# Attention 0 of a fused two-layer block: value matmuls in pairs of units, the first quad's scores begun sooner, five banks for the last scores, projections over two sets of banks

### Which function is being tuned?

```python
x = x + 0.5 * _L0_ffn_ref(_layernorm(x))        # F0a: 8 experts, top 2
x = x + _L0_attn_ref(_layernorm(x))             # A0:  the layer changed
x = x + 0.5 * _L0_ffn_ref(_layernorm(x))        # F0b
x = x + 0.5 * _L1_ffn_ref(_layernorm(x), ...)   # F1a: 16 experts, top 8
x = x + _L1_attn_ref(_layernorm(x), ...)        # A1:  one head of 128
x = x + 0.5 * _L1_ffn_ref(_layernorm(x), ...)   # F1b

def _L0_attn_ref(x, ...):                       # T = 2048, H = 16, L = 64, DH = 8
    q_lat = (x @ Wq_down).reshape(b, t, H, L)   # k_lat and v_lat alike
    q = concat(q_lat @ Wq_up_c, rope(q_lat @ Wq_up_e))   # 4 + 4 channels; k alike
    v = v_lat @ Wv_up
    scores = where(causal, q @ k.T / sqrt(DH), -inf)
    y = softmax(scores) @ v
    return y @ Wc
```

### What does the change do?

- **Pairs.** Value matmuls of two units are issued one after the other, up to three units behind the scores. A second buffer of exponentials (`probx`) holds the two extra units. It lies over the last two experts of W0, which are therefore copied to memory during F0a and read back before F0b needs them.
- **First quad.** The scores of quad 0, groups 0 to 2, start at place 30 (before 76.2) and are spread up to place 151.9, where they ended before.
- **Last scores.** In quad 3, group 3, the scores rotate over five banks (4, 5, 6, 0, 1), and the other users keep banks 2 and 3.
- **Projections.** The groups alternate between banks 0 to 3 and 4 to 7; the normalised input of groups 1 and 2 is transposed during group 0 and that of group 3 during group 1, and the statistics of group 3 have a chain of their own.

The declarations of the new semaphores are left out of the diff.

```diff
--- before.py
+++ after.py
@@ -33,6 +33,7 @@
 GT = GW // P
+LENT = 2
 E0, HID, CH = 8, 512, 4
@@ -79,6 +80,7 @@
         cwd0 = nc.dram_tensor("cwd0", (2, E0, GW), F32).ap()
+        w0d = nc.dram_tensor("w0d", (P, LENT, 4, HID), F32).ap()
         cwd1 = nc.dram_tensor("cwd1", (2, E1, GW), F32).ap()
@@ -140,6 +142,9 @@
             tabq = sb("tabq", [P, 2, 2 * P], F32, s)
+        with ExitStack() as s:
+            sb("w0_kept", [P, (E0 - LENT) * 4 * HID], F32, s)
+            probx = sb("probx", [P, 8, GW], F32, s)
         sb("region_a", [P, A_SIZE])
@@ -429,6 +437,19 @@
+        def apart_dve_stats(dve, n, g, xsem, xcount):
+
+            wait(dve, xsem, xcount)
+            for t in range(GT):
+                nc.vector.bn_stats(bst[:, GT + t, :], x[:, ds(g * GT + t, 1), :]).then_inc(lna_step, 1)
+            yield
+            dve.wait_ge(lna_step, GT)
+            for t in range(GT):
+                nc.vector.bn_aggr(mv[:, GT + t, :], bst[:, GT + t, :]).then_inc(lna_step, 1)
+            yield
+            v, y, a, b = (nt[:, i, GT:2 * GT] for i in range(4))
+            yield from inverse_root(dve, lna_step, 2 * GT, v, y, a, b, mv[:, GT:2 * GT, 1])
+
         def batch_dve_stats(dve, n, layer, xsem, xcount):
@@ -447,9 +468,11 @@
-        def pre_dve_normalise(dve, n, g, layer=None):
-            t0 = 0
-            if layer is None:
+        def pre_dve_normalise(dve, n, g, layer=None, apart=False):
+            t0 = GT if apart else 0
+            if apart:
+                dve.wait_ge(lna_step, 20)
+            elif layer is None:
                 dve.wait_ge(ln_step, n * LN + 20)
@@ -457,7 +480,7 @@
                 nc.vector.tensor_scalar(xn[:, t, :], x[:, ds(g * GT + t, 1), :], mv[:, t0 + t, 0:1], nt[:, 1, t0 + t:t0 + t + 1],
-                                        ALU.subtract, ALU.mult).then_inc(ln_step, LN - 3 if layer is not None and t == 0 else 1)
+                                        ALU.subtract, ALU.mult).then_inc(ln_step, LN - 3 if (apart or layer is not None) and t == 0 else 1)
@@ -693,9 +716,12 @@
-        def f0_sp(sp, g, u, r):
+        def f0_sp(sp, g, u, r, back=False):
             f0_sp_store(sp, g, u, r)
             for q in range(E0 // CW0):
+                if back and q == 2:
+                    sp.wait_ge(pv_ps, 40 * QUADS + RING)
+                    sp.dma_start(W0[:, E0 - LENT:, :, :].bitcast(F32), w0d).then_inc(w0_back, 16)
                 f0_sp_spread(sp, u, q)
@@ -732,6 +758,8 @@
                     pe.wait_ge(w0_done, 2 * e + 2)
+                if n and first and e == E0 - LENT and "A0" in layers:
+                    pe.wait_ge(w0_back, 16)
                 for c in range(CH):
@@ -1035,39 +1063,55 @@
-        def a0_pe_project(pe, n, g, last):
+        XT_BANK = (7, 7, 6, 0)
+        TILE_ORDER = ((0, 1, 2, 3), (0, 1, 3, 2), (1, 2, 3, 0), (0, 1, 2, 3))
+
+        def a0_pe_project(pe, n, g):
             pe.wait_ge(xT_done, n + g + 1)
-            wait(pe, pj_step, 2 * g)
-            for t in range(GT):
+            wait(pe, pj_step, 2 * (g - 1))
+            for k, t in enumerate(TILE_ORDER[g]):
+                if k == GT - 1 and g in (1, 2):
+                    pe.wait_ge(xT_done, n + g + 2)
                 w = slice(g * GW + t * P, g * GW + (t + 1) * P)
-                done = split3(pe, ps[:, t, :], xT_hi[:, w], xT_lo[:, w], a0w_hi[:], a0w_lo[:])
-                if t == GT - 1:
+                done = split3(pe, ps[:, 4 * (g % 2) + t, :], xT_hi[:, w], xT_lo[:, w], a0w_hi[:], a0w_lo[:])
+                if k == GT - 1:
                     done.then_inc(pj_ps, 1)
-                if t == 0 and not last:
-                    pre_pe_xT(pe, n + g + 1)
-
-        def a0_act_project(act, n, g, last):
-            if not last:
-                pre_act_xT(act, n + g + 1, g + 1)
+                if k == 0 and g == 0:
+                    pre_pe_xT(pe, n + 1, XT_BANK[1])
+            if g == 0:
+                pre_pe_xT(pe, n + 2, XT_BANK[2])
+            if g == 1:
+                pe.wait_ge(pj_step, 2)
+                pre_pe_xT(pe, n + 3, XT_BANK[3])
+
+        def a0_act_project(act, n, g):
+            for x_g in ((1, 2), (3,), ())[g] if g < GROUPS - 1 else ():
+                pre_act_xT(act, n + x_g, x_g, XT_BANK[x_g])
+            b = 4 * (g % 2)
             act.wait_ge(pj_ps, g + 1)
-            nc.scalar.activation(val[:, tiles(g), :, 0:4], ps[:, 0:GT, 0:QKC].rearrange("p t (h k) -> p t h k", k=4), ACT.Copy).then_inc(pj_copied, 1)
-            nc.scalar.activation(v0[:, tiles(g), :, 0:DH], ps[:, 0:GT, 3 * QKC:].rearrange("p t (h k) -> p t h k", k=DH), ACT.Copy).then_inc(pj_copied, 1)
-
-        def a0_dve_project(dve, n, g, xs):
-
-            if g + 1 < GROUPS:
-                pre_dve_xT(dve, n + g + 1, g + 1)
-            if g + 2 < GROUPS:
-                pre_dve_normalise(dve, n + g + 2, g + 2)
+            nc.scalar.activation(val[:, tiles(g), :, 0:4], ps[:, b:b + GT, 0:QKC].rearrange("p t (h k) -> p t h k", k=4), ACT.Copy).then_inc(pj_copied, 1)
+            nc.scalar.activation(v0[:, tiles(g), :, 0:DH], ps[:, b:b + GT, 3 * QKC:].rearrange("p t (h k) -> p t h k", k=DH), ACT.Copy).then_inc(pj_copied, 1)
+
+        def a0_dve_project(dve, n, g, chain):
+
+            b = 4 * (g % 2)
+            if g == 0:
+                go_on(chain, 2)
+                pre_dve_xT(dve, n + 1, 1, XT_BANK[1])
+                pre_dve_normalise(dve, n + 2, 2)
+                go_on(chain, 3)
+                pre_dve_xT(dve, n + 2, 2, XT_BANK[2])
+                whole(chain)
+                pre_dve_normalise(dve, n + 3, 3, None, True)
+            if g == 1:
+                pre_dve_xT(dve, n + 3, 3, XT_BANK[3])
             dve.wait_ge(pj_copied, 2 * g + 2)
                 table = rope0[:, tiles(g), i, :].unsqueeze(2).to_broadcast([P, GT, 2 * HEADS, 4])
-                nc.vector.tensor_tensor(o[:], ps[:, 0:GT, (1 + i) * QKC:(2 + i) * QKC].rearrange("p t (h k) -> p t h k", k=4), table, ALU.mult).then_inc(pj_step, 1)
+                nc.vector.tensor_tensor(o[:], ps[:, b:b + GT, (1 + i) * QKC:(2 + i) * QKC].rearrange("p t (h k) -> p t h k", k=4), table, ALU.mult).then_inc(pj_step, 1)
             dve.wait_ge(pj_step, 2 * g + 2)
             nc.vector.tensor_tensor(val[:, tiles(g), :, 4:8], rp1[:], rp2[:], ALU.add).then_inc(val_done, 1)
-            if g + 3 < GROUPS:
-                start_last(dve, n, *((x_done, xs) if n else (x_loaded, 16)))
@@ -1077,6 +1121,14 @@
         LAG = 76
+
+        FILL = ((0, 30), (10, 54), (36, 96), (78, 151.9))
+
+        def spread_at(blocks):
+
+            for (b0, p0), (b1, p1) in zip(FILL, FILL[1:]):
+                if blocks < b1:
+                    return p0 + (blocks - b0) * (p1 - p0) / (b1 - b0)
@@ -1085,8 +1137,8 @@
                 m_at = lambda blocks: base + 4 + blocks * (BLOCKS - 4) / BLOCKS
-                s_at = lambda blocks: base + LAG + 0.2 + blocks * (BLOCKS - 4) / BLOCKS
-                before_at = lambda blocks: s_at(blocks) - BLOCKS
+                s_at = lambda blocks: spread_at(blocks) if quad == 0 and blocks < before[3] else base + LAG + 0.2 + blocks * (BLOCKS - 4) / BLOCKS
+                before_at = lambda blocks: base - BLOCKS + LAG + 0.2 + blocks * (BLOCKS - 4) / BLOCKS
                 add = lambda at, kind, *args: steps.append((at, quad, kind) + args)
@@ -1110,7 +1162,7 @@
                     add(end + 1, "NM", g)
-                    tb = (tb - 1, base + LAG - 3.5, base + LAG + 10, tb)[g]
+                    tb = (tb - 1, base + LAG - 3.5, base + LAG + 10, tb)[g] if quad else (tb - 1, tb, tb, tb)[g]
                     add(tb, "TB", g)
@@ -1121,7 +1173,7 @@
                             add(at + 0.49 * min(4, 4 * g + 4 - kt), "CAUSAL", g, kt)
-                        if kt == 1 and g:
+                        if kt == 3 and g:
                             add(at + 1.51, "TO", g - 1)
@@ -1136,17 +1188,25 @@
                                 add(s_at(blocks), "P%d" % k, 0)
-                for g in range(GROUPS):
-                    add(before_at(before[3] + 16 * (g + 1)) + (2 if g < 3 else 0.1), "VQ", g)
+                for g in range(GROUPS if quad else 0):
+                    add(before_at(before[3] + 16 * (g + 1)) + (10 if g < 3 else 0.1), "VQ", g)
                     add(before_at(before[3] + 16 * (g + 1)) + 2 if g < 3 else m_at(before[3]) + 1, "KS", g)
+            for g in range(GROUPS):
+                steps.append((5 + before[g] + 3, 0, "VQ", g))
+                steps.append((5 + before[g] + 1, 0, "KS", g))
             steps.append((0.5, 0, "MW"))
-            placed, users = [], []
+            placed, held, turn, narrow = [], {}, 0, False
             for step in steps:
                 if step[2] in ("TQ", "TK", "MX", "TB", "TO", "YT", "WC", "P1", "P2", "P4"):
-                    placed.append((step, len(users) % 4, users[-4] if len(users) > 3 else None))
-                    users.append(step)
+                    bank = 2 + turn % 2 if narrow else turn % 4
```

(73 more changed lines are left out.)

### What did one profiled run look like?

The page is one execution under the profiler, slowest core; times in us unless marked ns, Lnnn a source line. Parts: engine busy times, 40 slices in busy tenths (PEclk is TensorE's granted clock), DMA queues, the critical chain, the costliest instruction groups (busy, mean ns, idle before and its releaser), DMA issues.

```text
span 1533.3 us, 21371 instructions
## 1 busy us (share of the span) xinstructions
PE 1414.8 (92%) x7180; PEld 1010.3 (66%) x7180; DVE 1103.4 (72%) x2583; ACT 944.4 (62%) x1635; POOL 418.6 (27%) x536
## 2 busy tenths in 40 slices
PE   4899996899999999999989999988998799988997
PEld 3688884555555555555437888767776589866776
DVE  6656786887777777777416777877788777767775
ACT  3668882157766767766768888745654455445554
POOL 8000002442351441421100000864553000024554
PEclk9999998689999999999999999999999899999999
DMA  6111110000000000000002211032331100022232
GB/s 192 47 42 43 42 41 1 1 1 1 1 1 1 1 1 1 1 1 1 1 0 99 96 45 54 28 111 84 111 111 62 42 15 15 8 83 84 111 111 82
DMA packets 23948, 68.06 MB, mean 44 GB/s; under 512 B 2592, under 2 KB 13088, under 8 KB 19552
## 3 DMA queue, kind: packets, MB, share of 16 engines
q1 hardware_dynamic: 23120, 66.67, 12.6%
q10 hardware_dynamic: 720, 0.04, 0.0%
HBM read 65.26 MB, written 1.44 MB: 44 GB/s over the span
## 4 chain that ended last, share of the span: by engine, by line
PE 68%; DVE 17%; ACT 7%; issue 6%; POOL 2%; DMA 0%; DVEq 0%; ACTq 0%; POOLq 0%; SPq 0%
PE ps L483 12%; PE ps L485 12%; PE ps L484 12%; PE ps L1223 9%; PE ps L1241 9%; PE ps L1204 9%; DVE hs L984 3%; ACT hs_hi L926 3%; DVE hs_lo L957 2%; PE ps L1631 1%; ACT prob L1324 1%; DVE ps L1347 1%; DVE h_lo L776 1%; DVE xn L459 1%; DVE mx L1350 1%
## 5 line engine op out<-in xcount | busy, mean ns | idle before, releaser
L1324 ACT ACTIVATE prob<-ps 128x512 f32<-128x512 f32 (+3 forms) x640 | 299.6, 538 | 130.7 <-PE ps L1241 128.2
L1350 DVE TENSOR_REDUCE mx<-ps 128x1 f32<-128x384 f32 (+2 forms) x384 | 220.0, 602 | 64.2 <-PE ps L1223 64.1
L1223 PE MATMUL ps<-kT_m,qT_m 128*128 128x512 f32 (+3 forms) x640 | 220.3, 425 | 5.5 <-POOL qT_m L1422 1.9
L765 ACT ACTIVATE h<-ps,b1T 128x512 f32<-128x512 f32 x256 | 167.1, 682 | 78.6 <-PE ps L485 63.9
L776 DVE TENSOR_TENSOR h_lo<-h,h_hi 128x1024 fp32r<-128x1024 f32 x128 | 160.6, 1255 | 58.8 <-ACT h_hi L770 58.8
L1223 PEld LDWEIGHTS ps<-kT_m,qT_m 128*128 128x128 f32 x640 | 116.8, 198 | 126.9 <-DVE mx L1350 58.4
L1347 DVE CUSTOM_DVE_ANT_0 ps<-ps,maskw 128x512 f32<-128x512 f32 (+3 forms) x256 | 155.9, 625 | 36.4 <-PE ps L1223 35.9
L957 DVE TENSOR_TENSOR hs_lo<-hs,hs_hi 128x512 fp32r<-128x512 f32 x136 | 113.3, 833 | 75.3 <-ACT hs_hi L926 74.4
L926 ACT ACTIVATE hs_hi<-hs 128x512 fp32r<-128x512 f32 x136 | 85.9, 631 | 124.7 <-DVE hs L984 124.7
L879 POOL TENSOR_TENSOR sgw<-sg,cwb1a 128x512 f32<-128x512 f32 x64 | 85.5, 1337 | 275.9 <-ACT sg L943 269.9
L1204 PE MATMUL ps<-prob,vq 128*32 128x512 f32 (+3 forms) x1280 | 150.1, 541 | 1.4 <-POOL prob L1412 1.2
(11 more groups left out here) (229 smaller groups left out, 2889.2 us busy)
## 6 DMA issues: line engine op xcount, KB each, us to landing
cwb<-cwd SPq DMA_DIRECT2D x32, 512.0 KB, 3.7
cwb1a<-cwd SPq DMA_DIRECT2D x16, 1024.0 KB, 4.7
cwb1b<-cwd SPq DMA_DIRECT2D x16, 1024.0 KB, 4.6
wraw<-in_W SPq DMA_DIRECT2D x16, 256.0 KB, 3.3
m1raw<-in_m SPq DMA_DIRECT2D x1, 3264.0 KB, 12.8
tabq<-in_rope SPq DMA_DIRECT2D x8, 256.0 KB, 3.0
tabk<-in_rope SPq DMA_DIRECT2D x4, 512.0 KB, 4.1
a0raw<-in_a0down SPq DMA_DIRECT2D x1, 1536.0 KB, 10.4
```

The lines of the kernel that those rows point to most:

```text
L765: nc.scalar.activation(h[:, c, :], ps[:, c, :], ACT.Gelu, bias=b1T[:, e * CH + c:e * CH + c + 1]).then_inc(h_done, 1)
L1223: nc.tensor.matmul(o, qT_m[:, g % 2, hd, t * P:(t + 1) * P], kT_m[:, k0:k1], start=True, stop=True).then_inc(mx_ps, 1)
L1324: nc.scalar.activation(prob[:, (u % 2) * 4 + hd, jd * P:], ps[:, 4 + i % 3, jd * P:], ACT.Exp, scale=SCALE0).then_inc(exp0_done, 1)
L1350: nc.vector.tensor_reduce(out=mx0[:, g % 2, t, hd, c:c + 1], in_=ps[:, bank, 0:w], axis=AX.X, op=ALU.max).then_inc(mx_done, 1)
```

### What were the times without the change?

| | before |
|---|---|
| time, median of 3 (lowest to highest) | 1540.61 us (1540.47 to 1542.62) |
| the profiled execution's own time | 1535.45 us |
| its span in the trace | 1533.3 us |
| mean granted TensorE clock | 0.968 |
| TensorE matmul busy | 1414.8 us (92%) |
| VectorE busy | 1103.4 us (72%) |
| ScalarE busy | 944.4 us (62%) |
| GpSimd busy | 418.6 us (27%) |
| 400 to 440 us: TensorE, VectorE, ScalarE busy, clock | 39.67, 30.81, 27.27 of 40 us, 1.00 |
| the chain that ended last: TensorE, VectorE, ScalarE, issue, GpSimd | 68%, 17%, 7%, 6%, 2% |
| exponentials of attention 0 (L1324), 640 | 299.6 us, mean 538 ns |
| value matmuls (L1204), 1280, in four column groups at once | 150.1 us, mean of one 541 ns |

### Did it help?

The kernel now needs 1.6% less time.

| | before | after |
|---|---|---|
| time, median (lowest to highest) | 1540.65 us (1540.47 to 1542.62) | 1516.91 us (1512.85 to 1518.7) |
| ratio, 95% interval | | 0.9839 [0.9818, 0.9861] |
| span of the profiled execution | 1533.3 us | 1510.7 us |
| mean granted TensorE clock | 0.968 | 0.977 |

The kernel is 23.7 us faster (1540.65 less 1516.91). The ratio is that of the means of the runs. Between the two profiled executions the spans differ by 22.6 us. The table cuts both at the same instructions: the first projection, the first maxima (MX) matmul of each quad, the end of the last one, the first score of quad 3's last group, and the end of the values.

What follows compares the result with a forecast made beforehand. TensorE was taken to bound most of attention 0, VectorE's row maxima the stretch before. Gains of 15 + 3.5 + 5 + 5 = 28.5 us off 1540.6 gave 1512 us, range 1498 to 1527.

Steps and rivals of the forecast that it cites:

- Pairs: Attention 0 before the last stage: pairing removes every second change into and out of value units, 18 us at most, 15 counted.
- the discount of 3 us: Attention 0's paired value matmuls: bursts of two units starve the other engines a little, so 15 us counted of 18.
- Last scores: Quad 3, group 3: five banks remove the exponential wait, ScalarE then bounds units at 2.4 us; 14 units by 0.25, 3.5 us.
- First quad: Quad 0: about six units, 12 us, move from the TensorE-bound to the VectorE-bound stretch, most of it cost back; net 5 us.
- Projections: Before the first quad: two bank sets free three waits, but normalising and transposing then set the pace; 5 us.
- The copies of W0: Copies of W0 to memory and back: they have idle queues and slack, so 0 us.
- the outcome that the forecast left open: First quad's VectorE-bound stretch: with more matmuls there, TensorE's clock may rise above half; no separate size given.
- The way to the other side: 270 to 340 us: half clock costs 15 us or more, bursts cancel pairing's gain; about 1550 us, slower 0.06.

### Why was the prediction right, and which of its terms were off?

The forecast was 1512 us, from four terms that summed to 28.5 us; the kernel went from 1540.65 to 1516.91 us, 23.7 us less. **The main cause of the gain, its largest single part, is that value matmuls come in pairs**: with single units put back alone, all else as changed, the kernel took 1526.72 us, and the stages from the first quad to the last group grew by 8.4 us. Behind it come the five banks for the last scores (7.0 us in their stage when undone), the projections (4.5 us against the kernel before; 7.0 when undone, of which 2.2 are a lower granted clock in that run) and the first quad's early scores (2.8 us). The parts overlap: undone one by one they sum to 25.2 us, or 23.0 without the clock's 2.2, where the same stages shrank by 22.2 in all. Two terms were too large and one too small, so the total came out closer than its parts.

- **Pairs: mechanism right, size nearly twice too large.** The forecast read 0.28 us for each change of the array into value matmuls and out of them, some 18 us in all, and took off 3 us because bursts of two units starve the other engines: 15 us. The trace after shows a pair in 1.85 us where two single units took 2.00, with one entry of 0.13 us saved. The Trainium skill says why such a change costs ("TensorEngine Tiling (Array Packing)", Key Properties): changing the tiling mode drains the array, changing the tile alone does not. The trace agrees: the eight records of the second unit behind those of the first add 0.86 us (1.93 for 1.07), four times 0.21. The step that failed is the discount of 3 us. In the steady quad the array saves 7.1 us and the quad shortens by 2.3. Around the 1.85 us of a pair VectorE sat idle for 1.30 us and ScalarE for 1.96, and behind it the intervals between score and maxima matmuls are longer. With row maxima and exponentials both cut to 128 columns the steady quad falls from 119.55 to 111.33 us; with either alone cut it falls by only 2.15 or 2.65. This fits waits for banks that the two engines had still to read; with the maxima short the pairs' gain rises from 2.39 to 3.85 us a quad. "TensorE is busy 39.67 of 40 us" was read as slack of the other engines, but short stalls between matmuls do not show as idle time in that figure. The count of changes was low as well: 144 units stand before the last group, so 72 pairs and not 64.
- **Last scores: right cause, term too small.** The forecast had ScalarE bound the unit at 2.4 us, four exponentials of 0.6, and so 3.5 us of gain. But eight of them in a row take 4.03 us and start 0.48 us apart: the recorded 0.6 us overlaps with the next one. The Trainium skill states such an overlap of back-to-back activations, about 93 ns ("ScalarE: Activation LUTs", What ACT_TABLE_LOAD costs); here it is 0.12 us. The group went from 44.06 to 38.57 us, 2.25 us a unit. Nearly all of it is the banks: with five banks and single units the group took 38.74 us, and with pairs on three banks 45.61, longer than before.
- **First quad: right direction, 2.8 us for the 5 forecast.** The forecast moved six units of scores and values, 12 us, out of the stretch that TensorE bounds into one that VectorE bounds. VectorE did bound it. The chain of waits of the kernel before, from 271 to 376 us (start us, us, what), has 33 maxima matmuls in a row and books them on TensorE, which looks like the opposite; the second row is the busy time of TensorE, weight loads and VectorE in that time:

```profile
298.30 17.24 PE ps L1223 x33
```

```profile
298.30:315.50 17.20, 17.20 (x34) 9.66 (x35) 17.20 (x46) 0.00 (x0) 0.00 (x0) 0.50 0.00 0
```

  VectorE is busy for all of it, while the columns of the 33 matmuls fill 12.1 us even at the 1.2 GHz of the granted clock of 0.50. With the scores among them the clock is 1.00 from 300 to 320 us, the outcome that the forecast left open, and with short maxima the first quad falls from 100.50 to 85.75 us. The step that failed is the amount that was moved out. With the scores late again quad 1 holds 160 score and 320 value records, and 156 and 304 with them early: only one unit of scores and two of values left it. It is 2.4 us shorter for that; the other scores only moved within quad 0, where starting them late costs 0.4 us.
- **Projections: right at 4.5 us for 5.** The forecast expected three waits for banks to go and normalising to take over. It did: the first wait is 4.63 us as before, now for normalised input, and the next two are 0.72 and 0.31 us, where they were 2.59 each. What it left out is that GpSimd then ends the stage: the first maxima matmul waits 4.56 us for masked queries, for 1.90 before.
- **The copies of W0: no cost found.** The stage that reads them back is no longer than before (736.15 us before, 734.77 after, from the last value to the end). The copy to memory lies in the first 238 us, which differ by 6 us between executions, so a cost of a few us would not show there; no run left the copies out.
- **The way to the other side did not come.** From 300 to 320 us the clock rose from 0.53 to 1.00, and in the steady quad pairs gave back two thirds of their saving and not all.

Two things stay open. The first quad shortened by 4.6 us, of which single units, late scores, three banks and old projections return 1.6, 0.4, 0.0 and -0.2 us when undone alone; the remaining 2.8 us may lie in two of them together, or in the places of the steps that copy keys and values, which no run here undid. With the scores late again the kernel keeps step with the one before for its first 88 maxima matmuls (45.65 and 45.71 us) and is 2.5 us ahead after 104 (57.78 and 60.27), where the first scores and values come in. That points at pairs or at those copies, and does not tell them apart. And the gain of pairs with both engines relieved was not measured, since single units were not run in that form.

### What carries over to other kernels?

Group matmuls of one tiling of the array, but count what the burst costs the engines that read TensorE's output: a burst longer than their banks hold turns the saving into waits (2.3 us left of 7.1 here, and a stage 1.5 us longer than before where there were only three banks). Give the burst its banks together with the grouping. Take an engine's bound from start to start of a full row of instructions, not from the duration of one, and look at the engine beside the one that a chain of waits names: TensorE was recorded as busy throughout where VectorE set the pace. When work is moved to relieve a stretch, count the instructions that leave it (one unit of scores and two of values here, for six forecast). Read changes of a few us by stage: quads agreed within 0.1 us from kernel to kernel while the first 238 us moved by 6.

### What was not expected of the hardware?

- Exponentials of 128x512 last 0.60 us and start every 0.48 us in a row.
- With the first quad's scores late, 32 maxima matmuls took 16.62 us at VectorE's pace (0.52 us each, where three in a row took 0.21 each at full clock). TensorE was recorded as busy for 19.89 of the 20 us from 300 to 320 us, and the granted clock was 0.59. With score and value matmuls among them the clock there was 1.00.
- Cutting VectorE's and ScalarE's work together saved 8.2 us of the steady quad, cutting either alone 2.15 and 2.65.
